# Finishing each tile's feed-forward one step earlier, and moving three of eight relus to VectorE

## The diff under test

From step 12 on, a tile's transpose, relus, g and output all lie in one step, around the two halves of the read, where before they were spread over two; step 11 finishes two tiles. Of each tile's eight relus, ScalarE keeps five (NRA); VectorE does three as max(W1 s, -b1), from a second copy of the transposed s in another PSUM bank, and W2 b1 of those three is added to b2 in advance by a small product. A read now waits for the scaled probabilities of its own key tile only at the last of its products in the first half.

```diff
--- before.py
+++ after.py
@@ -23,6 +23,7 @@
 CH0 = [sum(NCH[:jc]) for jc in range(NT)]
 
 LATE = 12
+NRA = 5
 BANK6, BANK7 = 6 * 512, 7 * 512
 
 
@@ -45,12 +46,13 @@
         if s >= 3:
             slot["o", s - 3] = n % 3
             n += 1
+    slot["o", 9] = 2
     for s in range(LATE, NT + 1):
         if s < NT:
             slot["s", s, 0] = 2
         slot["r", s - 1] = s % 2
-        slot["o", s - 3] = 2
-    slot["o", 14], slot["o", 15] = 1, 2
+        slot["o", s - 2] = 2
+    slot["o", 15] = 1
     return slot
 
 
@@ -114,6 +116,9 @@
     b1x = sbl("b1x", [128, 8], F32)
     bin2 = sbl("bin2", [128, 1], F32)
     b2c = sbl("b2c", [M, 1], F32)
+    b2x = sbl("b2x", [M, 1], F32)
+    nb1 = sbl("nb1", [128, 8], F32)
+    b1h = sbl("b1h", [128, 8], BF16)
     bq = sbl("bq", [128, 8], BF16)
     bk = sbl("bk", [128, 8], BF16)
     bv = sbl("bv", [128, 8], BF16)
@@ -165,7 +170,7 @@
     vX0, vV, vRep, vWc, vWu, vU, vVw, vSet, vOne = (
         sem("vX0"), sem("vV"), sem("vRep"), sem("vWc"), sem("vWu"), sem("vU"), sem("vVw"),
         sem("vSet"), sem("vOne"))
-    vB1 = sem("vB1")
+    vB1, vH, pB2 = sem("vB1"), sem("vH"), sem("pB2")
     vMax, vMin, vEb, vSum, vRc, vR0, vSc = (sem("vMax"), sem("vMin"), sem("vEb"), sem("vSum"),
                                             sem("vRc"), sem("vR0"), sem("vSc"))
     vY, vNm, vS, vG, vZp, vNm2, vZ = (sem("vY"), sem("vNm"), sem("vS"), sem("vG"), sem("vZp"),
@@ -377,6 +382,9 @@
             v.wait_ge(sFb, 64)
             v.scalar_tensor_tensor(b1x[:, :], w1c[:, :], bin2[:, 0:1], b1c[:, :],
                                    ALU.mult, ALU.add).then_inc(vB1, 1)
+            v.wait_ge(vB1, 1)
+            v.tensor_scalar(nb1[:, :], b1x[:, :], -1.0, None, ALU.mult).then_inc(vB1, 1)
+            v.tensor_copy(b1h[:, :], b1x[:, :]).then_inc(vB1, 1)
             v.wait_ge(sCst, 48)
             v.tensor_copy(bkrep.rearrange("p (c m) -> p c m", c=NDC),
                           bk[:, :].unsqueeze(2).to_broadcast([128, NDC, 128])).then_inc(vRep, 1)
@@ -453,6 +461,7 @@
 
         sp_ps = ps[:, BANK6:BANK6 + M]
         st_ps = ps[:, BANK7:BANK7 + 128]
+        s2_ps = ps[:, BANK6 + 128:BANK6 + 256]
 
         def sb_tok(it):
             return sb2[:, (it % 2) * 128:(it % 2 + 1) * 128]
@@ -515,9 +524,10 @@
             def read_v(it, vt, lo, hi):
                 k = SLOT["r", it]
                 if vt == 0 and lo == 0:
-                    t.wait_ge(vSc, CH0[it] + NCH[it])
                     into(k, (vY, it + 1))
                 for jc in range(lo, hi):
+                    if vt == 0 and jc == it:
+                        t.wait_ge(vSc, CH0[it] + NCH[it])
                     o = COFF[jc] + (it - jc) * 128
                     ins = t.matmul(ps[:, k * 1024 + vt * 512:k * 1024 + vt * 512 + 512],
                                    P[:, o:o + 128],
@@ -528,10 +538,14 @@
 
             def ffn_t(it):
                 t.wait_ge(vS, it + 1)
+                if it == 0:
+                    t.wait_ge(vB1, 4)
+                t.matmul(s2_ps, sb_tok(it), ident[:, :], start=True, stop=True)
                 t.matmul(st_ps, sb_tok(it), ident[:, :], start=True, stop=True).then_inc(pT, 1)
 
             def ffn_g(it):
-                t.wait_ge(aH, 8 * it + 8)
+                t.wait_ge(aH, NRA * (it + 1))
+                t.wait_ge(vH, (8 - NRA) * (it + 1))
                 for k in range(8):
                     ins = t.matmul(g_ps, w2d[:, k * M:(k + 1) * M],
                                    HT[:, (it % 2) * D + k * 128:(it % 2) * D + (k + 1) * 128],
@@ -550,33 +564,46 @@
 
             t.wait_ge(sFfn, 16 * 5)
             t.wait_ge(vSet, 2)
-            for s in range(NT):
-                if s < LATE:
-                    for c in range(NCH[s]):
-                        score(s, c)
-                    kprime(4 + s)
+            t.wait_ge(vB1, 3)
+            for k in range(NRA, 8):
+                ins = t.matmul(ps[0:M, BANK7:BANK7 + 1], w2d[:, k * M:(k + 1) * M], b1h[:, k:k + 1],
+                               start=(k == NRA), stop=(k == 7))
+            ins.then_inc(pB2, 1)
+            for s in range(LATE):
+                for c in range(NCH[s]):
+                    score(s, c)
+                kprime(4 + s)
+                if s == LATE - 1:
+                    ffn_g(s - 3)
                 if s >= 1:
                     read_v(s - 1, 0, 0, s)
-                if s >= LATE:
-                    score(s, 0)
-                if s >= 3:
+                if s == LATE - 1:
+                    ffn_o(s - 3)
+                    ffn_t(s - 2)
+                elif s >= 3:
                     ffn_g(s - 3)
                 if s >= 1:
                     read_v(s - 1, 1, 0, s)
+                if s == LATE - 1:
+                    ffn_g(s - 2)
+                if s >= 1:
                     read_s(s - 1)
-                if s >= 3:
-                    ffn_o(s - 3)
-                if s >= 2:
-                    ffn_t(s - 2)
-            read_v(15, 0, 0, 16)
-            ffn_g(13)
-            read_v(15, 1, 0, 8)
-            ffn_o(13)
-            ffn_t(14)
-            read_v(15, 1, 8, 16)
-            read_s(15)
-            ffn_g(14)
-            ffn_o(14)
+                if s == LATE - 1:
+                    ffn_o(s - 2)
+                else:
+                    if s >= 3:
+                        ffn_o(s - 3)
+                    if s >= 2:
+                        ffn_t(s - 2)
+            for s in range(LATE, NT + 1):
+                read_v(s - 1, 0, 0, s)
+                if s < NT:
+                    score(s, 0)
+                ffn_t(s - 2)
+                read_v(s - 1, 1, 0, s)
+                ffn_g(s - 2)
+                read_s(s - 1)
+                ffn_o(s - 2)
             ffn_t(15)
             ffn_g(15)
             ffn_o(15)
@@ -657,7 +684,16 @@
                 if it >= 2:
                     v.wait_ge(pO, it - 1)
                 v.tensor_scalar(gTs[0:M, (it % 2) * 128:(it % 2) * 128 + 128], g_ps,
-                                b2c[:, 0:1], None, ALU.add).then_inc(vG, 1)
+                                b2x[:, 0:1], None, ALU.add).then_inc(vG, 1)
+
+            def vrelu(it):
+                v.wait_ge(pT, it + 1)
+                if it >= 2:
+                    v.wait_ge(pG, it - 1)
+                for k in range(NRA, 8):
+                    v.tensor_scalar(HT[:, (it % 2) * D + k * 128:(it % 2) * D + (k + 1) * 128],
+                                    s2_ps, w1c[:, k:k + 1], nb1[:, k:k + 1],
+                                    ALU.mult, ALU.max).then_inc(vH, 1)
 
             def zpre(it):
                 v.wait_ge(pO, it + 1)
@@ -673,7 +709,13 @@
                 v.tensor_scalar(xsl(it), xsl(it), nmean[:, 16 + it:17 + it],
                                 rstd[:, 16 + it:17 + it], ALU.add, ALU.mult).then_inc(vZ, 1)
 
-            for s in range(NT):
+            v.wait_ge(pB2, 1)
+            v.tensor_tensor(b2x[:, :], b2c[:, :], ps[0:M, BANK7:BANK7 + 1],
+                            ALU.add).then_inc(vB1, 1)
+            v.wait_ge(vB1, 4)
+            for s in range(LATE):
+                if s >= 3:
+                    vrelu(s - 3)
                 if s >= 2:
                     resid(s - 2)
                 if s >= 4:
@@ -683,25 +725,36 @@
                     sev(s - 2)
                 if NCH[s] == 2:
                     smax(s, 1)
+                if s == LATE - 1:
+                    gev(s - 3)
                 if s >= 4:
                     norm2(s - 4)
                 scale(s)
-                if s >= 3:
+                if s == LATE - 1:
+                    vrelu(s - 2)
+                    zpre(s - 3)
+                    gev(s - 2)
+                elif s >= 3:
                     gev(s - 3)
-            resid(14)
-            zpre(12)
-            sev(14)
-            norm2(12)
-            gev(13)
-            zpre(13)
+            for s in range(LATE, NT + 1):
+                resid(s - 2)
+                zpre(s - 3)
+                sev(s - 2)
+                vrelu(s - 2)
+                if s < NT:
+                    smax(s, 0)
+                norm2(s - 4)
+                if s < NT:
+                    scale(s)
+                gev(s - 2)
             resid(15)
-            gev(14)
             zpre(14)
             sev(15)
+            vrelu(15)
             norm2(13)
-            norm2(14)
             gev(15)
             zpre(15)
+            norm2(14)
             norm2(15)
 
         @block.scalar
@@ -748,14 +801,14 @@
                 a.wait_ge(pT, it + 1)
                 if it >= 2:
                     a.wait_ge(pG, it - 1)
-                for k in range(8):
+                for k in range(NRA):
                     a.activation(HT[:, (it % 2) * D + k * 128:(it % 2) * D + (k + 1) * 128],
                                  st_ps, AF.Relu, bias=b1x[:, k:k + 1],
                                  scale=w1c[:, k:k + 1]).then_inc(aH, 1)
 
             a.wait_ge(vSet, 1)
```

(19 more changed lines are left out.)

## The computation

```python
queries, keys, values = mb @ Wq + bq, mb @ Wk + bk, mb @ Wv + bv   # (8, 2048, 1024)
logits = einsum('bik,bjk->bij', queries, keys)                     # -inf where j > i
probs = softmax(logits, axis=1) / sqrt(1024)                       # over i, the query axis
att = mb + einsum('bij,bjv->biv', probs, values)
x = layernorm(mb + att)
s = x @ Win + bin                                                  # 64 per token
h = relu(s[..., None] * W1 + b1)                                   # 64 x 16
g = einsum('btmh,mh->btm', h, W2) + b2
out = layernorm(x + g @ Wout + bout)
```

## The kernel as it stood

| | before |
|---|---|
| time, median of 3 runs | 352.94 us |
| profiled execution | 351.48 us |
| its span on the slowest core | 349.7 us |
| TensorE matmul busy | 305.2 us, 87% |
| ScalarE busy | 161.0 us, 46% |
| VectorE busy | 136.9 us, 39% |
| feed-forward relus on ScalarE (L752) | 46.5 us, 128 of 470 ns |

### Profiler output for the unedited kernel

How to read it: one execution, slowest core, us unless ns; L and a number is a source line. 1 busy time by engine, 2 the same in 40 slices (tenths; PEclk the granted TensorE clock), 3 DMA queues, 4 the chain that set the end, 5 groups by cost and what they waited for, 6 DMA issues and landing times.

```text
span 349.7 us, 5620 instructions; the slowest of 8 cores (344.4 to 349.7 us)
## 1 busy us (share of the span) xinstructions
PE 305.2 (87%) x2032; PEld 150.5 (43%) x2032; DVE 136.9 (39%) x300; ACT 161.0 (46%) x362; POOL 12.4 (4%) x22
## 2 busy tenths in 40 slices
PE   0757999969999999999999999999999778989611
PEld 0213444423555555445454545445554344544310
DVE  0114434340000103446466657635644344455442
ACT  2322000001223141456777796778558537776761
POOL 0009300000000000000000000000000000000000
PEclk9989999996999999999999999999999899999855
DMA  6999999999500590000003123212321210111131
GB/s 97 322 250 189 161 148 156 166 162 165 90 2 0 153 314 20 0 0 2 0 3 120 61 62 121 104 61 80 120 87 58 100 59 4 60 62 62 60 121 60
DMA packets 15899, 33.73 MB, mean 96 GB/s; under 512 B 3264, under 2 KB 6464, under 8 KB 15872
## 3 DMA queue, kind: packets, MB, share of 16 engines
q1 hardware_dynamic: 8464, 23.34, 20.8%
q0 software_dynamic: 7408, 10.04, 19.8%
HBM read 35.02 MB, written 8.39 MB: 124 GB/s over the span
## 4 chain that ended last, share of the span: by engine, by line
PE 61%; DMA 17%; ACT 8%; issue 4%; DVE 3%; SPq 3%; POOL 2%; ACTq 0%; DVEq 0%; POOLq 0%
PE ps L479 16%; DMA wqT_sb<-wqT 13%; PE ps L495 12%; PE ps L522 11%; PE ps L285 9%; DMA P_sb<-xt 4%; PE ps L324 4%; ACT HT_sb L752 3%; ACT junk_sb L738 2%; PE ps L546 2%; PE ps L536 2%; SPq L431 2%; PE ps L337 1%; DVE xs_sb L664 1%; ACT junk_sb L725 1%
## 5 line engine op out<-in xcount | busy, mean ns | idle before, releaser
L222 PE MATMUL ps<-wv_sb,xT_sb 128*128 128x512 bf16 x256 | 59.4, 391 | 16.2 <-DVE xT_sb L354 15.9
L522 PE MATMUL ps<-V_sb,P_sb 128*128 128x512 bf16 x272 | 66.6, 391 | 1.9 <-DVE xs_sb L664 1.9
L752 ACT ACTIVATE HT_sb<-ps,b1x_sb,w1c_sb 128x128 bf16<-128x128 f32 x128 | 46.5, 470 | 36.3 <-PE ps L531 36.3
L479 PE MATMUL ps<-xT_sb,Kp_sb 128*128 128x512 bf16 (+3 forms) x320 | 62.1, 347 | 0.0
L222 PEld LDWEIGHTS ps<-wv_sb,xT_sb 128*128 128x128 bf16 x256 | 24.8, 100 | 49.9 <-issue 23.4
L495 PE MATMUL ps<-xT_sb,B_sb 128*128 128x512 bf16 x192 | 43.4, 379 | 0.0
L422 ACT ACTIVATE B_sb<-ps 128x1024 bf16<-128x1024 f32 x8 | 8.2, 1024 | 76.0 <-PE ps L285 76.0
L479 PEld LDWEIGHTS ps<-xT_sb,Kp_sb 128*128 128x128 bf16 x320 | 29.3, 98 | 28.1 <-issue 0.2
L522 PEld LDWEIGHTS ps<-V_sb,P_sb 128*128 128x128 bf16 x272 | 25.7, 100 | 33.2 <-issue 5.2
L592 DVE TENSOR_REDUCE nm_sb<-ps 128x1 f32<-128x1024 f32 (+7 forms) x24 | 21.9, 912 | 34.8 <-PE ps L479 22.4
L285 PE MATMUL ps<-wqT_sb,wkT_sb 128*128 128x512 bf16 x128 | 31.6, 404 | 3.5 <-DMA wqT_sb<-wqT 3.5
(11 more groups left out here) (90 smaller groups left out, 206.7 us busy)
## 6 DMA issues: line engine op xcount, KB each, us to landing
xs_sb<-x SPq DMA_DIRECT2D x16, 512.0 KB, 4.9
z<-xs_sb SPq DMA_DIRECT2D x16, 512.0 KB, 2.7
Kp_sb<-wv SPq DMA_DIRECT2D x8, 512.0 KB, 10.6
P_sb<-xt SPq DMA_DIRECT2D x8, 256.0 KB, 11.3
xT_sb<-xt POOLq DMA_DIRECT2D x2, 1024.0 KB, 18.8
wkT_sb<-wkT POOLq DMA_DIRECT2D x1, 2048.0 KB, 33.8
wqT_sb<-wqT POOLq DMA_DIRECT2D x1, 2048.0 KB, 45.4
P_sb<-wvT POOLq DMA_DIRECT2D x1, 2048.0 KB, 58.4
```

The lines of the kernel that those rows point to most:

```text
L222: return t.matmul(ps[:, k * 1024 + vt * 512:k * 1024 + vt * 512 + 512], xT[:, kc * T + tt * 128:kc * T + tt * 128 + 128], wv[:, kc * D + v ...
L479: ins = t.matmul(ps[:, BASE[k] + s0:BASE[k] + s0 + sw], Kp[:, kc * T + jc * 128:kc * T + jc * 128 + 128], xT[:, kc * T + i0 + s0:kc * T + ...
L522: ins = t.matmul(ps[:, k * 1024 + vt * 512:k * 1024 + vt * 512 + 512], P[:, o:o + 128], V[:, jc * VS + vt * 512:jc * VS + vt * 512 + 512], ...
L752: a.activation(HT[:, (it % 2) * D + k * 128:(it % 2) * D + (k + 1) * 128], st_ps, AF.Relu, bias=b1x[:, k:k + 1], scale=w1c[:, k:k + 1]).th ...
```

## On the chip

The kernel now needs 2.8% less time.

The kernel after takes 342.4 us (median of four runs, 341.8 to 343.32) against 352.66 us for the kernel before beside it. The ratio is 0.9716, with a 95% interval of 0.9692 to 0.9741: 2.8% faster, about 10 us. One run of before (382.6 us) was disturbed and is not part of the ratio. The profiled execution took 342.3 us, with spans of 336.4 to 340.7 us.

The account below looks back on a forecast made before the run. TensorE was taken to bound steps up to 11 and to wait in the late ones; 9.5 + 2.3 - 2, about 10 us, takes 352.9 to 342.5 us, with 338.5 to 347.5 in 8 of 10 cases.

Parts of the forecast that it names:

- the waits and their size: Before tile 11's read, 1.94 us for a PSUM pair; at an output product, 1.92 us for g; some 12 us recoverable.
- The late steps: Each late step takes TensorE's own work, 8.5 to 9 us, plus a 0.5 us stall; 9.5 of 12 us won.
- a rest of 0.5 us at the output product: Stall left per late step, as VectorE runs three relus, row maximum, scaling and g in a row behind the transpose.
- one that the prediction counted as gone: TensorE's 1.94 us wait for the second residual to leave its PSUM pair; the change was to free that pair earlier.
- The clock: Between 275 and 331 us, granted clocks of 0.91 and 0.89 cost about another 3 us, counted among the recoverable time.
- The end: In the tail, the last relus directly follow the first statistics and five take about 1.8 us: 2.3 us saved.
- The losses: Second transpose per tile and short product, about 1 us; residual some 2 us later in steps 8 to 11, 1 us.
- the sum: Late steps 9.5 plus tail 2.3 minus losses 2: about 10 us, so 352.9 becomes 342.5 us.
- VectorE's price: Three relus on VectorE take about 0.9 us, priced by the 0.34 us evacuation of g.
- The way to no gain: VectorE's chain from transpose to g outlasts TensorE's work by 2 us in five late steps: 352.5 us; within 2%, 0.2.

## Looking back

### Why the prediction was right

**The main cause is the new order of the late steps (12 to 15, which have no key projection), and in it above all the place of one operation.** Before, the evacuation of g stood in VectorE's list behind the second normalization of an older tile, whose statistics ScalarE computed in the same step, behind the relus. So each late step ran serially through ScalarE and VectorE, while TensorE waited at the output product: 1.92, 1.40, 0.89 and 0.63 us in these steps and 2.31 us in the end, on the slowest core. With only g's evacuation moved ahead of that normalization and of the scaling behind it, the old kernel took 348.5 us against 354.1 beside it on that chip (ratio 0.9821). With the whole new order and all eight relus still on ScalarE it took 346.7 us (0.9771). The whole change gave 342.4 against 352.7 us (0.9716).

On cores whose granted clock stayed up, the time from the last transpose of step 10 to the start of the last tile's residual was 65.6 us before, 61.1 with g alone moved, 61.6 with the whole order and 59.9 with the whole change. So g's place alone brings 4.5 of the 5.7 us there. What the rest of the order adds lies behind that residual: 15.2 us to the end, against 16.9 with g alone moved. Two parts of the order, the second tile of step 11 and the read's later wait for the probabilities, were not run by themselves.

The prediction had the waits and their size right, but named this cause only in part. It said that the relus would now run under the same step's second read half, and that g is evacuated after the scaling; the normalization in front of the scaling, for which VectorE idled 2.41 us in step 12, it did not name. In the new order the relus do run there, and g still stands behind both; but the statistics of that normalization are ready from the step before.

**Moving the relus is not a gain by itself.** Three relus on VectorE in the old order made the kernel slower: 363.1 against 354.1 us. They stand ahead of the residual, wait for the transpose, and delay the first statistics and the release of PSUM pairs; TensorE's pause before tile 11's read grew from 1.94 to 4.02 us, and the clock fell on all eight cores behind it. In the new order the split helps: counted from the first score, the end moves from 204.7 us (eight relus on ScalarE) to 203.9 us on cores whose clock stayed up, and a pause of 0.82 us in step 11 goes, after which some cores ran at a lower clock. By times alone this share isn't settled, as the intervals of the two kernels overlap and they ran on different chips. With VectorE's relus behind the residual in steps 3 to 11, it is settled: that kernel, measured on the same chip as the one with eight relus on ScalarE, took 343.1 against 346.7 us. So the change as made gives away about 1.7 us of what the split can bring (the end at 203.9 instead of 202.2 us).

**The late steps (9.5 us forecast, 8.4 measured).** The forecast was that each late step takes TensorE's own work, 8.5 to 9 us, and a rest of 0.5 us at the output product, 2.5 us in all. Successive transposes of the kernel after are 9.1, 9.0, 8.8 and 8.8 us apart. The waits that stayed were 0.42, 0.24 and then nothing at the output product, and one that the prediction counted as gone: step 11 now finishes two tiles, and the output of the second waits 1.14 us for a residual to free its pair. Together they are 1.8 us, within the rest that was allowed. Most of the missing 1.1 us comes from where the stretch is taken to end. In the kernel after, the last residual stands in VectorE's list behind the evacuation of the g before it and starts 1.0 us after the last product of its read, where before it started 0.1 us after; counted to the end of that read, the late steps gained 9.3 us. From these two delays an estimate of what the new order still leaves there is 0.9 us; no run moved that evacuation, so this is not shown. And some cores of before had no lower clock to win back: there the late steps gained 5.6 us (65.6 to 60.0 on core 5), so 2.8 of the 8.4 us on the slowest core are the clock.

**The clock.** In the kernel before, TensorE paused 1.94 us ahead of tile 11's read; on the slowest core the granted clock of the following stretch was 0.73, a mix of 2.4 and 1.2 GHz, and 12 products took 4.44 us instead of 2.76. On two of eight cores it stayed 1.00. The Trainium skill, "TensorE: Matmul & The Clock Gate", section "What's actually happening", says that a gate passes a share of the clock's pulses by how busy the array has lately been. The rows agree that a lower clock follows a pause, on six of the eight cores. After the change, with a pause of 1.14 us in that place, all cores kept 1.00 there.

**The end (2.3 us forecast, 2.9 measured).** The forecast was that the last relus start right behind their transpose and are five instead of eight. That was right: they start 0.2 us behind it instead of 1.2, and five take 1.86 us instead of 2.91 for eight. The rest comes from a part that the sum left out: the last transpose now comes 4.3 us after the last residual's start instead of 5.4, as the first statistics no longer queue behind an older tile's second ones. Most of that is taken back by the later start of this residual: counted from the end of the last read, the end gained 2.0 us.

**The losses (2 us forecast, 1.6 measured).** The forecast was 1 us for a second transpose per tile and a short product in front, and 1 us for a residual that VectorE begins later in steps 8 to 11, behind its relus. From the first score to the last transpose of step 10 the kernel lost 1.6 us. With VectorE's relus put behind the residual it lost only 0.4 us, so 1.2 us are the residual that began later, as forecast. The 0.4 us that stay are the second transposes or VectorE's added work, which no run separates; together with the product in front, 0.25 us, that is less than the 1 us forecast.

**That the sum came within 0.1 us is luck in part.** By the stretches as measured, the late steps brought 1.1 us less than forecast, the end 0.6 us more and the losses were 0.4 us smaller, and these errors cancel. The sum also leaned on the clock of the slowest core of one execution: on the cores whose clock had stayed up in the kernel before, the same change gained 7.2 us from the first score to the end (211.1 to 203.9), not 9.8.

**VectorE's price.** Three relus were forecast at 0.9 us from the 0.34 us evacuation of g; they span 1.05 us, about three times that row, and delay the next operation by 0.97 us. The Trainium skill, "VectorE: DVE Perf Modes", section on the TRN2 errata, gives VectorE at 0.96 GHz 120 cycles plus the elements of a row over an acceleration factor, from PSUM to SBUF; worked out from it with that factor at 1, an estimate is 0.26 us each. The trace shows 0.32 us, a third of the 0.97, so the measurement decides.

**The other side.** The way to no gain was that VectorE's chain from the transpose to g would outlast TensorE's work by 2 us more in each late step. It outlasted it by 0.42 us in step 12, 0.24 in step 13 and nothing from step 14 on, since the statistics that the second normalization waits for are now computed a step earlier.

### What to carry to other kernels

When several engines share a pipelined step, follow the chain of waits once around and look for an operation that stands, in an engine's list, behind one with a later input: here one evacuation behind a normalization cost about half of what the whole change gained. Taking load off an engine helps only if what is moved doesn't stand, on the other engine, ahead of something that the step needs: three relus on VectorE cost 2.4% in the old order, and in the new one, behind the residual, gained 1%. A pause of the array can cost twice, as the clock may fall after it, and on some cores only; the slowest core then sets the time.

### What the runs showed of the hardware that wasn't expected

The same pause in the same kernel lowered the granted clock on some cores and not on others: 1.94 us ahead of tile 11's read was followed by a lower clock on six of eight cores before, and on five of eight with only g's evacuation moved. With three relus on VectorE in the old order the pause was 4.02 us, and all eight fell. With the new order and eight relus on ScalarE, two pauses of 0.82 and 1.14 us were followed by it on two cores (0.69 in one 5 us stretch) and not on the other six; a pause of 1.14 us alone, in the kernel after and in the one with the residual first, was followed by it on none. Such a core ended 1.5 to 2.8 us later. Small relus of 128 by 128 from PSUM cost nearly the same on both engines: 0.37 us each on ScalarE (1.86 for five) and 0.35 on VectorE (1.05 for three).
